# AdaLN transformer block on 8 cores: the LN1, modulation and V stage reordered as a deeper pipeline

**Profile.** The page is one execution under the profiler, slowest core; times in us unless marked ns, Lnnn a source line. Parts: engine busy times, 40 slices in busy tenths (PEclk is TensorE's granted clock), DMA queues, the critical chain, the costliest instruction groups (busy, mean ns, idle before and its releaser), DMA issues.

```text
span 2137.8 us, 31638 instructions; the slowest of 8 cores (2121.7 to 2137.8 us)
## 1 busy us (share of the span) xinstructions
PE 1784.2 (83%) x10416; PEld 626.9 (29%) x10416; DVE 1583.1 (74%) x1713; ACT 1421.1 (66%) x1504; POOL 77.1 (4%) x111
## 2 busy tenths in 40 slices
PE   0578769999999999999999985786876885886977
PEld 0233322323233222332222321232332332332333
DVE  3565628868678686877868766956798999997792
ACT  4454539999999999999999996866632322321310
POOL 1000000000000000000000010000000000000001
PEclk9899989999999999999999997998899998998998
DMA  9744155422322322223213164110332333343333
GB/s 279 137 106 114 40 133 178 135 66 77 74 85 71 92 73 51 85 71 95 71 36 102 59 166 151 36 50 0 108 109 99 116 126 95 117 137 118 118 119 128
DMA packets 122220, 215.10 MB, mean 101 GB/s; under 512 B 68304, under 2 KB 68432, under 8 KB 118480
## 3 DMA queue, kind: packets, MB, share of 16 engines
q1 hardware_dynamic: 89088, 140.73, 21.3%
q0 software_dynamic: 32688, 68.16, 11.5%
q10 hardware_dynamic: 288, 4.19, 0.7%
HBM read 186.98 MB, written 34.47 MB: 104 GB/s over the span
## 4 chain that ended last, share of the span: by engine, by line
PE 47%; DVE 18%; DVEq 14%; ACT 8%; DMA 6%; issue 5%; SPq 1%; ACTq 1%; POOL 0%; POOLq 0%
PE s_ps L1205 12%; PE pv_ps L1223 10%; PE aux L1153 10%; PE sm_ps L1236 6%; ACT pb L627 5%; DVEq L1062 3%; DVEq L1031 3%; DVE qt L1061 3%; DVE qt L1064 2%; DMA xs<-x 2%; DVEq L778 2%; DVE qa L1046 2%; DVEq L1047 2%; PE pj_ps L1287 2%; DMA wv<-wqkv 1%
## 5 line engine op out<-in xcount | busy, mean ns | idle before, releaser
L627 ACT ACTIVATE pb<-s_ps,negc 128x1024 bf16<-128x1024 f32 x1024 | 1050.3, 1125 | 59.8 <-PE s_ps L1207 50.9
L1205 PE MATMUL s_ps<-qb,kb 64*128 64x512 bf16 x1024 | 396.2, 387 | 36.2 <-ACT pb L627 29.2
L1207 PE MATMUL s_ps<-qb,kb 64*128 64x512 bf16 x1024 | 399.7, 390 | 0.0
L1223 PE MATMUL pv_ps<-pb,vb 128*64 128x512 bf16 x2048 | 322.1, 395 | 31.2 <-DVE so L904 27.0
L1153 PE MATMUL aux<-h,wqk 128*128 128x512 bf16 x768 | 288.0, 397 | 10.5 <-DVE nall L803 10.5
L1236 PE MATMUL sm_ps<-pb,ones 128*32 128x512 bf16 x2048 | 206.0, 392 | 0.0
L666 ACT ACTIVATE qa<-qt 128x2048 bf16<-128x2048 f32 (+1 forms) x32 | 57.7, 1803 | 219.1 <-DVE qt L1049 219.1
L1330 PE MATMUL dn_ps<-h2q,wgu 128*128 128x512 bf16 x704 | 163.1, 388 | 38.9 <-DVE hq L1080 22.1
L1205 PEld LDWEIGHTS s_ps<-qb,kb 64*128 64x128 bf16 x1024 | 94.9, 93 | 304.9 <-issue 303.2
L1153 PEld LDWEIGHTS aux<-h,wqk 128*128 128x128 bf16 x768 | 73.3, 97 | 220.6 <-issue 212.1
L716 DVE TENSOR_REDUCE wqs<-wtile 128x256 f32<-128x2048 f32 (+2 forms) x34 | 120.5, 3543 | 18.6 <-DMA wq_dr<-wout 17.3
(11 more groups left out here) (142 smaller groups left out, 2336.2 us busy)
## 6 DMA issues: line engine op xcount, KB each, us to landing
wgu<-wq_dr SPq DMA_DIRECT2D x44, 1024.0 KB, 4.9
wd<-wq_dr SPq DMA_DIRECT2D x41, 512.0 KB, 4.0
xs<-x SPq DMA_DIRECT2D x8, 2048.0 KB, 12.6
wtile<-wmod POOLq DMA_DIRECT2D x16, 1024.0 KB, 5.1
wq_dr<-wout SPq DMA_DIRECT2D x32, 512.0 KB, 2.8
wtile<-wgate POOLq DMA_DIRECT2D x11, 1024.0 KB, 7.0
wtile<-wup POOLq DMA_DIRECT2D x11, 1024.0 KB, 7.6
wtile<-wdown POOLq DMA_DIRECT2D x10, 1024.0 KB, 6.9
```

Of the source, the lines that this page charges most:

```text
L627: e.activation(pbuf[G % NPB][:], s_ps[G % 2][:], AF.Exp, bias=negc[pp % 2][:], scale=0.125).then_inc(s_E, 1)
L1205: e.matmul(s_ps[G % 2][:, 0:512], kb[u][0:64, P * kt:P * (kt + 1)], qb[u][0:64, QS * qs:QS * (qs + 1)], start=True, stop=True, tile_positi ...
L1207: e.matmul(s_ps[G % 2][:, 512:1024], kb[u][64:128, P * kt:P * (kt + 1)], qb[u][64:128, QS * qs:QS * (qs + 1)], start=True, stop=True, tile ...
L1223: i = e.matmul(pv_ps[64 * hi:64 * hi + 64, :], vb[pp % 2][:, kt + u, 64 * hi:64 * hi + 64], pbuf[(G + u) % NPB][:, QS * hi:QS * (hi + 1)], ...
```

**Timings so far.**

| what | value |
| --- | --- |
| median of 3 runs | 2145.99 us (2137.61 to 2251.19) |
| the profiled execution, span of its slowest core | 2137.8 us (the cores: 2121.7 to 2137.8) |
| TensorE matmul busy | 1784.2 us, 83% of the span |
| VectorE busy | 1583.1 us, 74% |
| ScalarE busy | 1421.1 us, 66% |
| 80 to 280 us (200 us): TensorE / VectorE / ScalarE busy | 162.1 / 121.4 / 93.7 us |

**Task.**

```python
mod = (silu(c) @ wmod).reshape(B, 6, 1, -1)        # c: [4, 1024], wmod: [1024, 6 * 1024]
sa, ca, ga, sb, cb, gb = (mod[:, i] for i in range(6))
ga, gb = (sign(g) * maximum(abs(g), 0.25) for g in (ga, gb))   # sign(0) = 1
h = layernorm(x) * (1 + ca) + sa                   # x: [4, 4096, 1024]
q, k, v = heads(h @ w_qkv)                         # 16 heads of 64
x = x + ga * (softmax(q / 8 @ k.T) @ v @ w_proj + b_proj)
h = layernorm(x) * (1 + cb) + sb
x = x + gb * ffn(h)     # SwiGLU, 2816 wide; inputs and weights of its products go through blockwise FP4
```

**Patch.**

- Moments run two slices ahead: `stats(0)` and `stats(1)` come before the slices, `stats(s + 2)` stands in the middle of iteration s. Mean and mean square have one PSUM bank each, and the next `stats` waits for `nmr1`, the last reader of them.
- Each half of V has two PSUM banks. V blocks, projections, norms and moments are interleaved on all three engines, and the last V block's eviction is moved into the next iteration.
- The modulation weights come in eight transfers on two queues instead of four; the cast, the squares and the moments of slice 0 stand among the eight products and sums.
- V's weights are asked for when the second modulation transfer has landed, not when slice 0 has.
- The second scratch row lies over K's buffer and not over the bf16 slice. The pair bound is computed inside the last iteration, and the wait for V's stores comes after the barrier.

```diff
-        mean1 = [psum(f"mean1_{i}", P, SL, m1) for i in range(2)]
-        ex21 = [psum(f"ex21_{i}", P, SL, m1) for i in range(2)]
-        v_ps = [psum(f"v_ps{i}", P, 512, m1) for i in range(2)]
+        mean1 = psum("mean1", P, SL, m1)
+        ex21 = psum("ex21", P, SL, m1)
+        v_ps = [psum(f"v_ps{i}", P, 512, m1) for i in range(4)]
...
     def prog_sync(e):
-        for i in range(0, 4, 2):
-            e.dma_start(wm[:, 4 * i:4 * (i + 1), :], wmod_in[:, 4 * i:4 * (i + 1), :]).then_inc(d_wm[i], 16)
+        for i in (0, 2):
+            e.dma_start(wm[:, 2 * i:2 * (i + 1), :], wmod_in[:, 2 * i:2 * (i + 1), :]).then_inc(d_wm[i], 16)
         e.dma_start(xs[0][:], xr[:, :, 0:SL]).then_inc(d_x[0], 16)
+        for i in (4, 6):
+            e.dma_start(wm[:, 2 * i:2 * (i + 1), :], wmod_in[:, 2 * i:2 * (i + 1), :]).then_inc(d_wm[i], 16)
...
+        barrier(e, 1)
         for i in range(4):
             e.wait_ge(d_vs[i], 16 * (KT // 4))
-        barrier(e, 1)
...
     def prog_gpsimd(e):
-        e.wait_ge(d_x[0], 16)
+        e.wait_ge(d_wm[1], 16)
         e.dma_start(wv_sb[:], wqkv_r[:, :, 2 * D:3 * D]).then_inc(d_wv, 16)
...
     def prog_vector(e):
         e.wait_ge(s_silu, 1)
+        for i in range(4):
+            mod_product(i)
+        cast(0)
+        for i in range(4, 7):
+            mod_product(i)
+        variance(0)
+        mod_product(7)
+        mean_rstd(0)
         e.wait_ge(s_red, 2 * KC)
-        cast(0)
         e.tensor_scalar(ca1[:], modc[:, KC:2 * KC], 1.0, None, ALU.add).then_inc(s_mod, 1)
-        variance(0)
         for g in range(4):
             normalise1(0, g)
         cast(1)
+        variance(1)
+        mean_rstd(1)
+        cast(2)
         for s in range(NSL):
             nxt = s + 1 < NSL
+            a, b = T0[s], T0[s] + 1 if T0[s + 1] > T0[s] + 1 else None
             if nxt:
-                variance(s + 1)
+                normalise1(s + 1, 0)
+            if s >= 1:
+                evict_v(4 * s - 1)
+            evict_tile(a)
+            if nxt:
+                normalise1(s + 1, 1)
             evict_v(4 * s)
+            norm_max(a)
...
+            if nxt:
+                normalise1(s + 1, 2)
             evict_v(4 * s + 1)
             if nxt:
-                normalise1(s + 1, 0)
-                normalise1(s + 1, 1)
+                normalise1(s + 1, 3)
+            if s + 2 < NSL:
+                variance(s + 2)
+            if b is not None:
+                evict_tile(b)
+            if s + 2 < NSL:
+                mean_rstd(s + 2)
+            if s + 3 < NSL:
+                cast(s + 3)
             evict_v(4 * s + 2)
...
     def prog_tensor(e):
         def value(kt, half):
-            if kt >= 1:
-                e.wait_ge((s_vd, s_va_)[half], kt)
+            if kt >= 2:
+                e.wait_ge((s_vd, s_va_)[half], kt - 1)
...
         stats(0)
+        stats(1)
         e.wait_ge(d_wv, 16)
+        e.wait_ge(d_id, 16)
         for s in range(NSL):
-            if s + 1 < NSL:
-                stats(s + 1)
+            a, b = T0[s], T0[s] + 1 if T0[s + 1] > T0[s] + 1 else None
             e.wait_ge(s_h, s + 1)
-            for kt in range(4 * s, 4 * s + 4):
-                value(kt, 0)
-                value(kt, 1)
-            for t in range(T0[s], T0[s + 1]):
-                project(t, 0, KC)
-                if t >= 1:
-                    norm(t - 1)
-        norm(11)
...
+            if s == 0:
+                value(0, 0)
+                value(0, 1)
+                project(a, 0, KC)
+            else:
+                project(a, 0, KC)
+                value(4 * s, 0)
+                value(4 * s, 1)
+            norm(a)
+            value(4 * s + 1, 0)
+            value(4 * s + 1, 1)
...
+            if s + 2 < NSL:
+                stats(s + 2)
+            if b is not None:
+                project(b, 0, KC)
+            value(4 * s + 2, 0)
+            value(4 * s + 2, 1)
...
+            if b is not None:
+                norm(b)
+            value(4 * s + 3, 0)
+            value(4 * s + 3, 1)
         barrier(e, 1)
```

More of the change, by code:

```diff
@@ L130, in build @@
         scr1_t = sb("scr1", [P, 2, D], F32, m1)
-        mean1 = [psum(f"mean1_{i}", P, SL, m1) for i in range(2)]
-        ex21 = [psum(f"ex21_{i}", P, SL, m1) for i in range(2)]
-        v_ps = [psum(f"v_ps{i}", P, 512, m1) for i in range(2)]
+        mean1 = psum("mean1", P, SL, m1)
+        ex21 = psum("ex21", P, SL, m1)
+        v_ps = [psum(f"v_ps{i}", P, 512, m1) for i in range(4)]
         aux = [psum(f"aux{i}", P, 512, m1) for i in range(2)]
     scr1 = scr1_t[:]
-    scr2 = xb1[:].rearrange("p c n -> p (c n)").bitcast(F32).rearrange("p (r k) -> p r k", r=2)
+    scr2 = kb[1][:].bitcast(F32).rearrange("p (r k) -> p r k", r=2)
     with contextlib.ExitStack() as m3:
@@ L206, in build @@
     d_cc, d_bp, d_id = sem("d_cc"), sem("d_bp"), sem("d_id")
-    d_wm = sems("d_wm", 4)
+    d_wm = sems("d_wm", KC)
     d_x = sems("d_x", 3)
@@ L212, in build @@
         sem(n) for n in ("s_silu", "s_mod", "s_cast", "s_xsq", "s_stat", "s_m2a", "s_vara", "s_rsa", "s_ya", "s_h"))
-    s_one, s_v, s_vd, s_va_ = sem("s_one"), sem("s_v"), sem("s_vd"), sem("s_va_")
+    s_one, s_v, s_vd, s_va_, s_nmr = sem("s_one"), sem("s_v"), sem("s_vd"), sem("s_va_"), sem("s_nmr")
     d_vs = sems("d_vs", 4)
@@ L539, in prog_scalar @@
         act_table(e, 18)
-        for i in range(1, 4, 2):
-            e.dma_start(wm[:, 4 * i:4 * (i + 1), :], wmod_in[:, 4 * i:4 * (i + 1), :]).then_inc(d_wm[i], 16)
+        for i in (1, 3, 5, 7):
+            e.dma_start(wm[:, 2 * i:2 * (i + 1), :], wmod_in[:, 2 * i:2 * (i + 1), :]).then_inc(d_wm[i], 16)
         e.wait_ge(d_cc, 16)
@@ L551, in squares, with mean_square @@
             e.activation(xsq1[:], xs[s % 3][:], AF.Square).then_inc(s_xsq, 1)
-        def rstd_first(s):
+        def mean_square(s):
             e.wait_ge(s_stat, s + 1)
@@ L556, in rstd_first @@
                 e.wait_ge(s_ya, 4 * s)
-            e.activation(rstd1[:], mean1[s % 2][:], AF.Square).then_inc(s_m2a, 1)
+            e.activation(rstd1[:], mean1[:], AF.Square).then_inc(s_m2a, 1)
+        def rstd_first(s):
             e.wait_ge(s_vara, s + 1)
@@ L574, in evict_v @@
                 e.wait_ge(d_vs[kt % 4], 16 * (kt // 4))
-            e.copy(vst[kt % 4][:, 512:1024], v_ps[1][:]).then_inc(s_va_, 1)
+            e.copy(vst[kt % 4][:, 512:1024], v_ps[2 + kt % 2][:]).then_inc(s_va_, 1)
         def bound(pp):
@@ L584, in bound, with mod_sum @@
             e.activation(negc[pp % 2][:], nsq[:], AF.Identity, scale=-0.125).then_inc(s_negc, 1)
-        for i in range(KC):
+        def mod_sum(i):
             e.wait_ge(s_pr, i + 1)
@@ L590, in prog_scalar @@
                 e.activation(row, row, AF.Copy, accum_out=modc[:, 2 * i + r:2 * i + r + 1]).then_inc(s_red, 1)
+        for i in range(4):
+            mod_sum(i)
         squares(0)
+        mod_sum(4)
+        mod_sum(5)
+        mean_square(0)
+        mod_sum(6)
         rstd_first(0)
+        mod_sum(7)
         squares(1)
@@ L596, in prog_scalar @@
             affine(0, g)
+        mean_square(1)
+        rstd_first(1)
+        squares(2)
         e.wait_ge(s_one, 1)
@@ L600, in prog_scalar @@
             if nxt:
-                rstd_first(s + 1)
-            evict_v(4 * s)
[L603 to L607, removed]
+                affine(s + 1, 0)
+            if s >= 1:
+                evict_v(4 * s - 1)
+            if nxt:
+                affine(s + 1, 1)
+            evict_v(4 * s)
             if nxt:
                 affine(s + 1, 2)
+            if s == NSL - 1:
+                bound(0)
+            evict_v(4 * s + 1)
+            if s + 2 < NSL:
+                mean_square(s + 2)
+            if nxt:
                 affine(s + 1, 3)
-            evict_v(4 * s + 3)
             if s + 2 < NSL:
-                squares(s + 2)
-        bound(0)
+                rstd_first(s + 2)
+            if s + 3 < NSL:
+                squares(s + 3)
+            evict_v(4 * s + 2)
+        evict_v(KT - 1)
         barrier(e, 1)
@@ L767, in variance, with mean_rstd @@
             e.wait_ge(s_m2a, s + 1)
-            e.tensor_tensor(rstd1[:], ex21[s % 2][:], rstd1[:], ALU.subtract).then_inc(s_vara, 1)
+            e.tensor_tensor(rstd1[:], ex21[:], rstd1[:], ALU.subtract).then_inc(s_vara, 1)
+        def mean_rstd(s):
             e.wait_ge(s_rsa, s + 1)
-            e.scalar_tensor_tensor(nmr1[:], mean1[s % 2][:], -1.0, rstd1[:], ALU.mult, ALU.mult)
+            e.scalar_tensor_tensor(nmr1[:], mean1[:], -1.0, rstd1[:], ALU.mult, ALU.mult).then_inc(s_nmr, 1)
             e.drain()
@@ L784, in evict_v @@
                 e.wait_ge(d_vs[kt % 4], 16 * (kt // 4))
-            e.tensor_copy(vst[kt % 4][:, 0:512], v_ps[0][:]).then_inc(s_vd, 1)
+            e.tensor_copy(vst[kt % 4][:, 0:512], v_ps[kt % 2][:]).then_inc(s_vd, 1)
         def evict_tile(t):
@@ L814, in pair_product, with mod_product @@
```

(87 more changed lines are left out.)

**After the run.** New time over old: 0.9821, so faster.

The changed kernel takes 2103.34 us (median of 4 runs, 2101.14 to 2105.83), against 2143.21 us before (median of 4 runs): a ratio of 0.9821, 95% interval 0.9803 to 0.9838, some 39 us less (40 by the two medians, 38 by the ratio).

What follows compares the result with a forecast made beforehand. The first stage was taken to be bound by waits, with nothing at full rate. Saving 41 us in the slices and 7 in the head, 48 together, takes about 2142 us to 2094 us, range 2076 to 2118.

Steps and rivals of the forecast that it cites:

- the head: Start of the first stage up to the first V matmul: V's weights asked for earlier bring it from 81 to near 74 us, gaining 7.
- the case given the best chance: Whole kernel: faster by over 2%, chance 0.58; within 2% had 0.38 and slower by over 2% had 0.04.
- the slices: First stage from the first V matmul to the barrier: 154 + 5 + 8 = 167 us instead of 208, saving 41.
- its way to a slower result: First stage: V's weights delay the first V matmul to near 95 us and slices stay at 26 us, giving 2156 us.

**Why the prediction was right in its range and wrong in the head.**

The forecast was 2094 us (2076 to 2118); 2103.34 us were measured, 39 us less than before where 48 had been forecast. At a ratio of 0.9821 it is not faster by over 2%, the case given the best chance, but just within. Of the 48, the head took 10.9 (3.9 us later in place of 7 earlier), the slices gave 2.6 more (43.6 in place of 41) and the end of the stage took 1.6: 38.1, beside 38.6 at the end of the program (medians of the eight cores). The range of 42 us had room for the miss in the head.

- **Right: the stage was slowed by waits and not by TensorE's work, and what it saves arrives at the end.** The forecast took attention to start earlier by what the first stage saves, and nothing else to change. The first score matmul came 39.8 us earlier, the end of the program 38.6 (medians of the eight cores).
- **Right: the slices.** Forecast were 154 us of matmuls at full rate behind the first V matmul, some 5 for small matmuls and 8 for remaining waits, 167 in place of 208. Measured from the first V matmul to the first score were 164.0 in place of 207.6, a saving of 43.6 us. The 704 matmuls at 0.2155 us are 151.7 of it; the remaining waits were 6.8 us, some 3.2 more were lost to matmuls at the lower clock, and 2.3 are left for the small ones. This is the main cause of the result: but for one wait of 4.9 us in the first slice, TensorE no longer waits inside the slices. In the changed kernel it is busy for all of each 20 us stretch from 100 to 240 us, and a slice with two projections takes 20.9 us.
- **Not in the forecast: that the change's parts gain little without each other.** The second V bank alone gave 0.26% (2138.2 us, 199.4 us for the same stretch). The new order and the long lead with one bank gave nothing that can be measured in the whole time (ratio 0.9986, 0.9948 to 1.0024; 194.2 us). Both banks and the new order, but with the moments only one slice ahead, took 2133.5 and 2141.1 us (196.3 us). The last two also carry the later start of the head (first V matmul 5.3 and 4.7 us later than before), so the stretch is the fairer measure: the second bank alone saves 8.2 us of it, the order and lead with one bank 13.4, 21.6 together, where the whole change saves 43.6. The old order with two banks and the long lead was not run; that it too would lose the gain is not shown. Each engine goes through its program in order, so a missing part leaves waits in the slices: V's blocks for evictions behind casts (24.0 us with one bank), projections for the reduction of an earlier one (14.9 with two banks alone), or their norms for evictions behind the moments' chain (22.4 with the moments one slice ahead). TensorE's idle time in this stretch, 44.7 us before, was still 32.6 with the second bank alone, 30.6 with the order and one bank, and 25.2 with the moments one slice ahead, and the matmuls at the lower clock cost 11.6, 7.7 and 17.0 us more than at full rate, against 7.6 before. In the whole change both are small (6.8 and 3.2).
- **Wrong: the head.** The step that failed is the one that put the first V matmul near 74 us, 7 earlier than before. It came at 84.9 (median of the cores), 4 later. With V's weights asked for early they landed at 50 us on the profiled core, and nothing waited for them there; but slice 0 landed at 51.8 us instead of 42.4, the second half of the modulation products began only at 54.6, and normalisation, cast and moments of slice 1 followed in order. The forecast had named that the weights share the queues with the modulation weights and the slice, but gave the sharing no price; its way to a slower result had half of it (a first V matmul at 95 us). With the request for these weights (and the projections' behind them) alone put back behind slice 0, the first V matmul stood at 75.3 us and the kernel took 2094.9 us, 11 us better by the ratios (0.9769 against 0.9821). So the early request, meant as a gain of 7, cost about 10. Without it the first V matmul stands 5.7 us earlier than before, so the rest of the new head gained most of what the forecast had put down to the early request.
- **Small: the end of the stage.** 1.6 us of the lead are lost between the first score and the 21st exponential. V's load is now asked for after the barrier and after the last store, among loads of modulation weights, and TensorE waits 16.1 us for it on the profiled core; before, it was asked for at once and TensorE waited 2.8 us for it, but then 9.9 us for the norm of a projection, held up on VectorE by the modulation weights. So most of the longer wait takes the place of another. All four kernels with V's load behind the barrier and the stores lose lead here (1.6 to 3.5 us), and the kernel with the second V bank alone, which asks as before, does not. That this order is the cause was read from the traces and not tried by itself.

**What to carry to other kernels.**

A pipeline of engines that run in order is as good as its last stall: take one wait away and look for the next engine that stands behind the same instruction, before judging the part by itself. Here a second bank, a new order and a longer lead together took 43.6 us out of the stretch; the second bank alone took out 8.2, order and lead without it 13.4, and bank and order without the lead 11.3. And an earlier load is not free when the queues are full: price what it delays, not only what it hurries; here the right trigger was the landing of the data that was needed first.

**What the runs showed of the hardware that was not expected.**

- A wait can cost more than itself, and not the same each time. With the moments one slice ahead, behind a wait of 3.29 us on TensorE the next 16 matmuls of 512 columns took 6.55 us (0.427 from start to start in most of them, the 1.2 GHz level; the granted clock of that stretch was 0.53); a block of 16 just before had taken 3.62 with the end of its pipeline (0.2155 from start to start, the 2.4 GHz level). The Trainium skill, page "TensorE: Matmul & The Clock Gate", section on what is actually happening, gives these two levels for an array that has been idle and one that has been busy; the traces agree with both (0.427 and 0.2155 us a matmul). Six waits of that length in this kernel's trace cost 1.7 to 2.9 us more each at the lower clock. With one bank, four waits of 2.27 us cost nothing twice (16 matmuls in 3.61 us, granted clock 1.00) and 1.7 us twice (one of these blocks took 5.30 us at a granted clock of 0.60). So a short wait was no safe wait here.
- A converting load weighs by more than what lands. In the first 60 us of the changed kernel the software queue, which here loads f32 weights as bf16, took 27.1% of the DMA engines' time for 2.51 MB that landed, while the main hardware queue moved 8.60 MB in 50.0%: 10.8 against 5.8% per MB, 1.9 times as much. By the f32 bytes that it reads, twice those that land, it is 5.4% per MB, about the same as the other; so the numbers fit a cost by bytes read, and no run separates that from the queue itself. V's weights are 4 MB in f32, 2 MB as landed; with the projections' behind them they held slice 0 back by 9 to 11 us.
